# Relative-position attention: the position scores shifted by a trip through DRAM in place of a rotation on chip

**Trace summary.** How to read it: one execution, slowest core, us unless ns; L and a number is a source line. 1 busy time by engine, 2 the same in 40 slices (tenths; PEclk the granted TensorE clock), 3 DMA queues, 4 the chain that set the end, 5 groups by cost and what they waited for, 6 DMA issues and landing times.

```text
span 717.4 us, 21251 instructions
## 1 busy us (share of the span) xinstructions
PE 608.2 (85%) x6490; PEld 467.3 (65%) x6490; DVE 639.4 (89%) x1576; ACT 442.9 (62%) x794; POOL 472.9 (66%) x750
## 2 busy tenths in 40 slices
PE   0897338999999999999999999999999982775653
PEld 0574226888888888888888888888888871332332
DVE  3777416999999999999999999999999989899976
ACT  1575103777777777777777777777777764642132
POOL 4268015787777778777777877777787734266453
PEclk9998869999999999999999999999999995896787
DMA  8470101111111111111111111111111100000001
GB/s 271 150 289 21 38 18 27 30 33 32 31 31 29 31 28 31 30 30 32 29 32 27 30 30 30 32 28 32 28 30 30 29 4 0 0 1 0 15 15 29
DMA packets 32889, 29.29 MB, mean 41 GB/s; under 512 B 7385, under 2 KB 30169, under 8 KB 32537
## 3 DMA queue, kind: packets, MB, share of 16 engines
q1 hardware_dynamic: 31248, 27.95, 13.4%
q10 hardware_dynamic: 1520, 0.76, 0.4%
q0 software_dynamic: 96, 0.26, 0.1%
HBM read 20.76 MB, written 7.14 MB: 39 GB/s over the span
## 4 chain that ended last, share of the span: by engine, by line
PE 73%; DVE 13%; DMA 4%; SPq 3%; ACT 3%; issue 2%; POOL 1%; POOLq 0%; ACTq 0%; DVEq 0%
PE bank L1303 16%; PE bank L1292 14%; PE bank L1294 9%; PE bank L1284 8%; PE bank L1318 7%; PE bank L1295 6%; DMA qv_st<-qv_parts 3%; SPq L341 2%; DVE v_next L1102 2%; PE bank L1234 2%; PE bank L1285 2%; PE bank L1235 2%; PE bank L1387 2%; DVE xn L1118 2%; DMA x<-in_L_attn_w 1%
## 5 line engine op out<-in xcount | busy, mean ns | idle before, releaser
L961 DVE CUSTOM_DVE_ANT_0 work<-bank,mask,start 128x640 f32<-128x640 f32 x256 | 240.8, 941 | 0.8 <-issue 0.7
L654 ACT ACTIVATE work<-bank 128x512 f16<-128x512 f32 x256 | 152.8, 597 | 108.1 <-PE bank L1303 108.1
L679 ACT ACTIVATE arena<-work,shift_now 128x640 f32<-128x640 f32 x256 | 211.7, 827 | 11.3 <-DVE shift_now L961 3.0
L1292 PE MATMUL bank<-waves,arena 128*128 128x128 f16 (+3 forms) x768 | 209.4, 299 | 0.0
L938 DVE SCALAR_TENSOR_TENSOR work<-bank,work 128x512 f16<-128x512 f32 x256 | 174.8, 683 | 2.6 <-ACT work L654 1.4
L1295 PE MATMUL bank<-waves,arena 128*128 128x128 f16 x768 | 167.8, 218 | 0.0
L456 POOL TENSOR_TENSOR arena<-arena 128x256 f32<-128x256 f32 x128 | 93.2, 729 | 98.3 <-DVE arena L887 98.3
L1303 PE MATMUL bank<-small,arena 128*128 128x128 f32 x1024 | 154.7, 273 | 0.0
L1294 PE MATMUL bank<-waves,arena 128*128 128x384 f16 (+2 forms) x576 | 149.9, 272 | 0.0
L1303 PEld LDWEIGHTS bank<-small,arena 128*128 128x128 f32 x1024 | 113.6, 140 | 6.1
L468 POOL TENSOR_TENSOR arena<-arena 128x128 f32<-128x128 f32 x256 | 111.3, 455 | 6.1 <-ACT arena L679 6.1
(11 more groups left out here) (202 smaller groups left out, 789.2 us busy)
## 6 DMA issues: line engine op xcount, KB each, us to landing
qv_st<-qv_parts SPq DMA_DIRECT2D x192, 24.0 KB
qu_st<-qu_parts SPq DMA_DIRECT2D x192, 24.0 KB
k_st<-k_parts SPq DMA_DIRECT2D x192, 24.0 KB
qv_parts<-arena SPq DMA_DIRECT2D x4, 384.0 KB, 3.5
qu_parts<-arena SPq DMA_DIRECT2D x4, 384.0 KB, 3.7
k_parts<-arena SPq DMA_DIRECT2D x4, 384.0 KB, 3.6
mask<-in_c_mask SPq DMA_DIRECT2D x1, 1280.0 KB, 13.2
x<-in_L_attn_w SPq DMA_DIRECT2D x2, 512.0 KB, 7.5
```

What stands on the lines that cost most here:

```text
L654: act.activation(probT[:, u % 4, 0, :], B(4 + u % 2), ACT.Copy, scale=P_TOP).then_inc(S["hi_done"], 1)
L679: act.activation(prob[:, i, :], s_sb[:, i, :], ACT.Exp, bias=shift_now[:, u:u + 1], scale=-1.0).then_inc(S["exped"], 1)
L961: dve.tensor_tensor_reduce(s_sb[:, i, :], bank[par][:, :, :].rearrange("p a c -> p (a c)")[:, 0:WIDE], mask[:, i, :], scale_neg[:, 0:1], s ...
L1292: pe.matmul(main[:, 0:edge], g_low, waves[:, 0, pw, 0:edge], start=False, stop=(done and edge == L))
```

**Starting point.**

| | before |
|---|---|
| time, median of 3 runs (lowest to highest) | 726.37 us (718.15 to 728.96) |
| the profiled execution: time, span | 719.24 us, 717.4 us |
| busy PE, DVE, ACT, POOL | 608.2, 639.4, 442.9, 472.9 us |
| DMA moved, mean rate | 29.29 MB, 41 GB/s |
| HBM read, written | 20.76 MB, 7.14 MB |

**Reference program.**

```python
def _rel_shift(x):
    B, H, Lq, Lr = x.shape
    xp = jnp.concatenate([jnp.zeros((B, H, Lq, 1), x.dtype), x], axis=-1)
    xp = xp.reshape(B, H, Lr + 1, Lq)
    return xp[:, :, 1:].reshape(B, H, Lq, Lr)[..., Lr - Lq:]
r = _sin_rpe(Lq, D, w.dtype)                       # 1023 positions, sin and cos
rp = (r @ Wr.T).reshape(2 * Lq - 1, H, d_head).transpose(1, 0, 2)
AC = jnp.einsum('bhid,bhjd->bhij', q + u_bias[None, :, None, :], k)
BD = jnp.einsum('bhid,hjd->bhij', q + v_bias[None, :, None, :], rp)
BD = _rel_shift(BD)
attn = jax.nn.softmax((AC + BD) * scale, axis=-1)
out = jnp.einsum('bhij,bhjd->bhid', attn, v)
```

**Patch.** The rotation is gone. The projected positions rp (1024 columns a head, two of them unused or zero) are made once in the prologue, split like k, and kept on chip. A pair is one batch and head (64 pairs, four row blocks each). For each pair, three pairs ahead, TensorE multiplies q + v with the 640 positions that each row tile can reach; ScalarE copies these raw strips (five chunks of 512 columns) to a buffer; one transfer writes them to DRAM, and another reads them back with each row starting one element earlier, which is the shift. VectorE adds them to the content scores and takes the row bound; ScalarE takes the exponential in place; TensorE transposes it; VectorE copies it out in f32; and v, 32 columns wide for each key tile, is multiplied with the turned rows, each key tile to its own 32 PSUM partitions, two heads in one bank. A second product with a fixed table adds the four key tiles and turns the result. GpSimd has next to no work in the loop. The loop is unrolled, the masks and the shifted v rows are gone, and twelve steps of the feed-forward network now carry the first 15 raw chunks.

The diff, cut to its core:

```diff
+RAW_ACT = (0, 1, 2, 3, 4)
...
+def window_pieces():
+    pieces = [[] for _ in range(CHUNKS)]
+    for i in range(TPB):
+        first = (TPB - 1 - i) * P
+        for shift, lo, hi in ((0, first, L), (1, L, first + WIN)):
+            while lo < hi:
+                at = i * WIN + lo - first
+                n = min(hi - lo, L - at % L)
+                pieces[at // L].append((at % L, n, i * P + shift, lo))
+                lo += n
+    return pieces
+PIECES = window_pieces()
...
+        windows = nc.dram_tensor("windows", (AHEAD, P, RAWC), F32, kind="Internal").ap()
...
+        v_ext = sb("v_ext", [P, 2, TPB, H, VS])
...
+        raw_sb = arena[:, 0:2 * RAWC].rearrange("p (a n) -> p a n", a=2)
...
+        bd = [a.rearrange("p (i n) -> p i n", i=TPB) for a in bd_rooms]
...
+        probT = area(2048, 2, TPB, L)
...
+        def by_act(g):
+            return g < AHEAD * CHUNKS or g % CHUNKS in RAW_ACT
+        def raw_bank(g):
+            return B(6) if g < AHEAD * CHUNKS else B(4 + g % 2)
...
+        def raw_spot(g):
+            n, c = divmod(g, CHUNKS)
+            return raw_sb[:, n % 2, c * L:(c + 1) * L]
...
+            def q_rows(scr, n):
+                at = scr[n // H, n % H]
+                return bass.AP(at.tensor, at.offset, [[0, SPLITS], [L, SPLITS * DH], [1, L]])
+            def load_qv(n):
+                if n % H == 0:
+                    sp.wait_ge(parts_out[n // H], 64)
+                if n >= 2:
+                    sp.wait_ge(S["raw_done"], CHUNKS * (n - 1))
+                sp.dma_start(qv_st[0:ROWS, n % 2, 0:L],
+                             q_rows(qv_parts, n)).then_inc(ld_qv[n % 2], 16)
+            def load_quk(n):
+                if n >= 2:
+                    sp.wait_ge(S["scored"], TPB * (n - 1))
+                sp.dma_start(qu_st[0:ROWS, n % 2, :],
+                             q_rows(qu_parts, n)).then_inc(ld_quk[n % 2], 16)
+                for r in range(SPLITS):
+                    rows = slice(r * SPLITS * DH, (r + 1) * SPLITS * DH)
+                    sp.dma_start(k_st[rows, n % 2, :],
+                                 k_parts[n // H, n % H, :, r:r + SPLITS]).then_inc(ld_quk[n % 2], 16)
...
+            def store_window(n):
+                after_raw_out(sp, CHUNKS * n + CHUNKS - 2)
+                after_raw_out(sp, CHUNKS * n + CHUNKS - 1)
+                if n >= AHEAD:
+                    sp.wait_ge(window_in[n % AHEAD], 16 * (n // AHEAD))
+                sp.dma_start(windows[n % AHEAD], raw_sb[:, n % 2, :]).then_inc(window_out[n % 2], 16)
+            def load_window(n):
+                sp.wait_ge(window_out[n % 2], 16 * (n // 2 + 1))
+                if n == 2:
+                    sp.wait_ge(S["turned_w"], TURNS)
+                if n >= AHEAD:
+                    sp.wait_ge(S["summed"], TPB * (n - AHEAD + 1))
+                at = windows[n % AHEAD]
+                sp.dma_start(bd[n % AHEAD], bass.AP(at.tensor, at.offset + P - 1, [[RAWC - 1, P], [WIN, TPB], [1, L]]))\
+                    .then_inc(window_in[n % AHEAD], 16)
+            load_qv(0)
+            load_qv(1)
+            load_quk(0)
+            load_qv(2)
+            store_window(0)
+            load_qv(3)
+            store_window(1)
+            load_window(0)
+            store_window(2)
+            load_window(1)
+            for n in range(PAIRS):
+                if n + 1 < PAIRS:
+                    load_quk(n + 1)
+                if n + 4 < PAIRS:
+                    load_qv(n + 4)
+                if n + 2 < PAIRS:
+                    load_window(n + 2)
+                if n + AHEAD < PAIRS:
+                    store_window(n + AHEAD)
             for i in range(TPB):
                 sp.wait_ge(S["fin"], i + 1)
...
-            def rotate(n, par, half, free):
...
-                cols = slice(half * 256, half * 256 + 256)
-                pool.tensor_tensor(g_sum[:, half, :], turned_g[:, half, 0:256], turned_g[:, half, 256:512],
-                                   ALU.add).then_inc(S["g_sum"], 1)
-                pool.tensor_tensor(g_sb[:, par, 0, cols], turned_g[:, half, 0:256], turned_g[:, half, 256:512],
...
-                pool.tensor_tensor(g_sb[:, par, 1, cols], g_sum[:, half, :], g_sb[:, par, 0, cols],
-                                   ALU.subtract).then_inc(S["g_ready"], 1)
...
-            def merge(U, i):
-                pool.wait_ge(S["exped"], U + 1)
-                cols = slice(i * P, i * P + P)
-                pool.tensor_tensor(prob[:, i, cols], prob[:, i, cols], prob[:, i, L:WIDE],
-                                   ALU.add).then_inc(S["merged"], 1)
...
-                                   group(v_next, i).rearrange("p n (h d) -> p n h d", h=H),
-                                   group(e1v, i).unsqueeze(3).to_broadcast([P, NB, H, DH]), ALU.mult).then_inc(S["next_share"], 1)
...
+            def spread_values(b):
+                pool.wait_ge(S["v_out"], b + 1)
+                if b >= 2:
+                    pool.wait_ge(S["pvd"], (b - 1) * H)
+                for odd in range(2):
+                    at = odd * (DH + 1)
+                    pool.tensor_copy(v_ext[:, b % 2, :, odd::2, at:at + DH],
+                                     o_all[:, TPB * b:TPB * b + TPB, odd::2, 0:DH]).then_inc(S["v_ext"], 1)
...
+            def raw_out(g):
+                act.wait_ge(S["raw_done"], g + 1)
+                n, c = divmod(g, CHUNKS)
+                if n >= 2:
+                    act.wait_ge(window_out[n % 2], 16 * (n // 2))
+                act.activation(raw_spot(g), raw_bank(g), ACT.Copy).then_inc(S["raw_act"], 1)
...
-            def high_half(U, u, first):
-                act.wait_ge(S["turned"], U + 1)
-                if not first:
-                    act.wait_ge(S["pvd"], U - 3)
-                act.activation(probT[:, u % 4, 0, :], B(4 + u % 2), ACT.Copy, scale=P_TOP).then_inc(S["hi_done"], 1)
...
+            def exponentials(U):
+                n, i = divmod(U, TPB)
+                act.wait_ge(S["summed"], U + 1)
+                act.activation(s_sb[:, U % 4, :], s_sb[:, U % 4, :], ACT.Exp, bias=s_max[:, U % 8:U % 8 + 1],
+                               scale=-1.0).then_inc(S["shifted"], 1)
+            def output_out(n):
+                act.wait_ge(S["pvd"], n + 1)
+                if n // 2 >= 2:
+                    act.wait_ge(S["picked"], n // 2 - 1)
+                act.activation(o_sb[:, n // 2 % 2, :], B(6), ACT.Copy).then_inc(S["o_out"], 1)
+            for n in range(PAIRS):
+                for i in range(TPB):
+                    U = TPB * n + i
+                    for part in ((i,) if i < TPB - 1 else (i, i + 1)):
+                        if n + AHEAD < PAIRS and by_act((n + AHEAD) * CHUNKS + part):
+                            raw_out((n + AHEAD) * CHUNKS + part)
+                    if i == 0 and n % 2 == 1 and n >= 3:
+                        output_out(n - 2)
+                    exponentials(U)
+            output_out(PAIRS - 1)
             for n in range(2):
                 act.wait_ge(S["wcd"], n + 1)
...
-            for t in range(T):
-                dve.wait_ge(S["tok"], t + 1)
-                bank_t = B(2 + t % 6)
-                dve.tensor_copy(q_u[:, t % 2, :], bank_t[:, 0:D]).then_inc(S["q_u"], 1)
-                dve.wait_ge(S["q_u"], t + 1)
-                dve.tensor_tensor(prod0[:, t, :], bank_t[:, 2 * D:3 * D], q_u[:, t % 2, :], ALU.mult).then_inc(S["neg"], 1)
-            dve.wait_ge(S["neg"], T)
...
-            def o_evacuate(h, b, n):
-                dve.wait_ge(S["pvd"], 4 * n + 4)
...
-            def low_half(U, u):
-                dve.wait_ge(S["hi_done"], U + 1)
-                dve.scalar_tensor_tensor(out=probT[:, u % 4, 1, :], in0=B(4 + u % 2), scalar=P_TOP, in1=probT[:, u % 4, 0, :],
-                                         op0=ALU.mult, op1=ALU.subtract).then_inc(S["evaced"], 1)
...
+            def add_scores(U):
+                n, i = divmod(U, TPB)
+                dve.wait_ge(S["scored"], U + 1)
+                if i == 0:
+                    dve.wait_ge(window_in[n % AHEAD], 16 * (n // AHEAD + 1))
+                if U >= 4:
+                    dve.wait_ge(S["turned"], U - 3)
+                dve.tensor_tensor_reduce(s_sb[:, U % 4, :], B(U % 2), bd[n % AHEAD][:, i, :], -SCALE, BIG, ALU.add, ALU.min,
+                                         s_max[:, U % 8:U % 8 + 1]).then_inc(S["summed"], 1)
+            def turned_out(U):
+                n, i = divmod(U, TPB)
+                dve.wait_ge(S["turned"], U + 1)
+                if i == 0 and n >= 2:
+                    dve.wait_ge(S["pvd"], n - 1)
+                dve.tensor_copy(probT[:, n % 2, :, i * P:(i + 1) * P],
+                                B(2 + U % 2).rearrange("p (c q) -> p c q", c=TPB)).then_inc(S["exped"], 1)
+            def outputs(g):
+                b, h = 2 * g // H, 2 * g % H
+                dve.wait_ge(S["picked"], g + 1)
```

(159 more changed lines are left out.)

591 lines of the change are left out of this document (166 added, 425 removed).

**Estimate beforehand.** DMA, just ahead of ScalarE, was to set the pair at about 7.0 us, 0.3 less than before, times 64 some 20 us less. With some 18 us less outside the loop, about 724 us became 686, range 635 to 750.

**After the run.** The edit cost 16.9% of the run time.

The changed kernel takes 846.73 us (median of 10 runs, 841.82 to 852.6) against 726.42 us before (10 runs, 718.15 to 728.96): 1.169 times as long, 95% interval 1.164 to 1.174. Its profiled execution took 852.82 us, with a span of 850.7 us.

A forecast was written before the change was run, and what follows sets the result against it.

The forecast's parts named there:

- What the engines have to do: Engine work per pair in the loop: VectorE some 5.6 us, ScalarE 6.1, TensorE up to 7.9, far less with overlap.
- ScalarE's 6.1 us a pair: In the loop: five raw chunks, four exponentials, an output copy every second pair; with DMA hidden, about 629 us in all.
- the four column groups of the f32 value products: TensorE's value products in the loop: 3.5 us a pair one after another, far less if overlapping, taken as likelier.
- What falls away outside the loop over the blocks: Outside the loop: shifted token products, value splits and the last key's share go, some 18 us less.
- DMA takes 6.9 us a pair, 2.58 MB at 375 GB/s: New DMA in the loop: 1.31 MB out, 1.05 back, 0.22 of rows, at the rate estimated for full engines.
- The load waits for the store: In the loop's DMA: the read back waits for its store; no time of its own given in the main sum.
- Its way to the other side: Slower case for the loop: DMA reaches only 300 GB/s, 8.6 us a pair, about 788 us; chance of slower 0.19.
- the row-shifted 2 KB reads: Read back from DRAM in the loop: with the load's wait, named as what could hold DMA to 300 GB/s.
- The rows of q and k, 0.22 MB a pair: Row loads in the loop: counted within the 2.58 MB a pair at about 375 GB/s, with no separate time.

**Why the prediction was wrong.**

The forecast was 686 us, 635 to 750; the time is 846.7 us, 17% over the kernel before. **The main cause is the trip of the raw strips through DRAM, 2.36 MB for each of 64 pairs.** With the strips of only three pairs stored and read, all engine work kept, the kernel took 601.4 us. Of the 245.3 us between, 109.6 are still there when the 16 DMA engines are full, and 135.7 went with the way the transfers were issued and laid out. Each line but the last keeps the changes of the lines above it:

| step | time, us | a pair, us |
|---|---|---|
| changed kernel | 846.7 | 9.66 |
| stores issued from ScalarE's queue, not behind the read in SyncE's program | 794.3 | 8.79 |
| row loads fetched earlier, so that nothing waits for them | 763.5 | 8.34 |
| row loads in single runs of 72 (other) rows in place of three times 24 | 711.0 | 7.42 |
| no trip (row loads as in the changed kernel) | 601.4 | 5.76 |

Point by point:

- *What the engines have to do* was right, a little too high. The forecast set ScalarE's 6.1 us a pair as the bound once DMA is hidden, 629 us in all; without the trip the pair takes 5.76 us and the kernel 601.4, with ScalarE busy 141 of 150 us and TensorE 139. It also took it as likelier that the four column groups of the f32 value products (each key tile's product goes to its own 32 PSUM partitions) overlap: eight records take 1.07 us a pair there, not 3.5.
- *What falls away outside the loop over the blocks* was right: some 18 us forecast, 15.6 us measured.
- *DMA takes 6.9 us a pair, 2.58 MB at 375 GB/s* is the step that failed. The rate was read from a stretch of the prologue (285 GB/s at a share of 0.76) and was then used as if the engines would be full throughout. The changed kernel runs at a share of 0.82 and 266 GB/s, 9.66 us a pair: some 7.9 us of transfers, 324 GB/s for full engines in place of 375, and some 1.7 us in which the engines stand empty. So the rate was some 1.0 us too kind, and the empty time, which the forecast put at next to nothing, is the larger error. It comes from a chain. SyncE's program has the read of a pair's strips wait until their store has landed, and the next store behind that read; so a store, 9 to 10 us from issue to landing, waits for the one before (stores make up 72.3% of the chain of waits from 300 to 600 us), and between two of them the engines are next to empty: a share of 0.24 from 420 to 421.5 us, 0.00 from 422. With the stores issued from ScalarE's queue the same bytes took 52 us less, 794.3 us. That is not the wait alone: the share stayed at 0.82, a pair's transfers went from 7.9 to 7.2 us, and the stores had a second hardware queue as well. With row loads early and in runs of 72 too, the empty time is almost gone: a share of 0.96 and 339 GB/s, 7.42 us a pair.
- *The load waits for the store* stood in the prediction, but in a half sentence without a price. Its way to the other side, 300 GB/s and 788 us, had the wait in it and was too small by 59 us. Its other ground, the row-shifted 2 KB reads, was not borne out: with the reads not shifted the kernel took 874.9 us, and with 8 KB pieces 841.7.
- *The rows of q and k, 0.22 MB a pair*, were counted as bytes. In the trace they run at a share of 0.19 to 0.24, which is three or four of sixteen engines. With the stores on ScalarE's queue and the rows early, loading as many rows in one run of 72 took the kernel from 763.5 to 711.0 us; that run also has three row loads a pair to issue in place of five. The Trainium skill has the rule (DMA: Bandwidth & Descriptors, Rules for kernel authors): by it an outermost dimension below 16, such as "a leading zero-stride broadcast of c copies", "confines the whole DMA to at most c engines", for the q rows three. The trace agrees: a share of 0.19, and without the trip exactly three row packets under way in 46 of the 86 us that have any. In the changed kernel itself this was hidden: with the rows of only two pairs loaded it took 857.8 us, no less, since the chain of stores alone held the period.
- *The granted clock* was not forecast. It fell from 1.00 in the loop before to about 0.80; single stretches show 0.50, the lower of its two levels (1.2 of 2.4 GHz), as from 403 us, after TensorE had waited 2.7 us for the rows. The mean record of a transpose went from 273 to 344 ns. It goes with the trip and its waits: without the trip the clock stands at 1.00. What it cost in turn was not measured by itself; TensorE's lines make up 13% of the chain of waits.

The Trainium skill says of issuing from several engines (DMA: Bandwidth & Descriptors, Issuing engines are not separate DMA queues) that it saves only the sequencer's time to issue. Here the move of the stores to a second issuer was worth 52 us: it took a wait out of an in-order program and gave the stores a queue of their own.

Shown are the cost of the trip and the size of each step in this order. Not isolated are three things: the wait from the second queue in the first 52 us; in the last 52 us the engines that the rows run on from the fewer and quicker issues; and the reason why the read from DRAM moves some 180 to 260 GB/s at a full share where the store moves 410 to 440.

**What to carry to other kernels.**

A transfer in a steady loop is priced by its chain before its bytes over a rate: write down for each issue which landing it waits for and what stands behind it in the same program, and add a store's whole 9 us where the next store stands behind that landing. A read that must wait for its store belongs to another issuer than the next store (52 us here, with the second queue that came along), and small loads belong several steps ahead (31 us here). Look at the DMA share while a small load runs alone: 0.2 is what three of sixteen engines give. Laying such loads out in one run, with fewer issues, was worth another 52 us here.

**What the runs showed of the hardware.**

- At a full share the store from SBUF to DRAM moved 410 to 440 GB/s and the read back some 180 to 260; mixed and almost without gaps 339 at a share of 0.96.
- The read's 2 KB packets took 84 ns in the median throughout, but 132 in the mean with the stores on the same queue and 107 with the stores on ScalarE's.
- A read with each row starting 4 bytes earlier was not slower than one without the shift: the kernel took 846.7 against 874.9 us.
- Four f32 products with 32 columns each, into four groups of 32 PSUM partitions, took 1.07 us together at a granted clock of 1.00, where eight records of some 440 ns (the prologue's f32 products, 7.1 us for 16 records) one after another would take 3.5.
